# Routed tiles in two parts of 64 slots, taken two tiles to a step

### What does this kernel compute?

```python
routing = jax.nn.softmax(x @ gate_w.T, axis=-1)        # 2048 tokens x 16 experts
topw, sel = jax.lax.top_k(routing, 2)
topw = topw / jnp.sum(topw, axis=-1, keepdims=True)
combine = jnp.zeros((T, E)).at[jnp.arange(T)[:, None], sel].set(topw)
hmid = jax.nn.silu(jnp.einsum('th,eih->tei', x, w1)) * jnp.einsum('th,eih->tei', x, w3)   # h = 512, i = 128
moe_out = jnp.einsum('tei,ehi->th', hmid * combine[:, :, None], w2)
shared = jax.nn.silu(x @ ws_gate.T) * (x @ ws_up.T) @ ws_down.T
out = x + tanh(g_ffn) * (moe_out + sigmoid(x @ shared_gate_w.T) * shared)
```

### What was edited?

A tile has two parts of 64 slots, and each part has its own expert; 40 tiles hold any routing. Both layers of a tile run as two column strips of TensorE's array, 64 columns each: the first part at `tile_position=(0, 0)` with weights addressed by a register, the second at `(0, 64)` with weights that VectorE (w1, w3) and ScalarE (w2) first copy to a fixed place. TensorE takes two tiles to a step, first their transposes, then their layers. The ring of gathered rows has three places, not four, and the table of experts has 80 entries.

```diff
-NT = B * P * TOPK // P + E - 1
+PARTS = 2
+PW = P // PARTS
+NT = -(-(B * P * TOPK // PW + E - 1) // PARTS)
+GROUP = 2
+GROUPS = NT // GROUP
-RING = 4
+RING = 3
...
+        w13_second = [xnT[:, :, u * 2 * I:(u + 1) * 2 * I] for u in range(2)]
...
+            def first_layer(t):
+                u = t % 2
+                need(pe, xgT_saved, t + 1)
+                need(pe, hid_done, t - 1)
+                if t == 0:
+                    need(pe, x1s_done, 1)
+                need(pe, second_w13, t + 1)
+                for c in range(DC):
+                    at = c * P + PW
+                    pe.matmul(bank[4 + u][0:PW, 0:2 * I], xgT[:, u, c * P:at],
+                              w13[:, bass.ds(expert[t] * DC + c, 1), :], start=(c == 0), stop=(c == DC - 1),
+                              tile_position=(0, 0))
+                    mm = pe.matmul(bank[4 + u][PW:P, 0:2 * I], xgT[:, u, at:(c + 1) * P], w13_second[u][:, c, :],
+                                   start=(c == 0), stop=(c == DC - 1), tile_position=(0, PW))
+                mm.then_inc(up_done, 1)
+
+            def second_layer(t):
...
+                need(pe, second_w2, t + 1)
+                pe.matmul(bank[2 + u][0:PW, :], hidT[:, u, 0:PW], w2[:, bass.ds(expert[t], 1), :],
+                          start=True, stop=True, tile_position=(0, 0))
+                pe.matmul(bank[2 + u][PW:P, :], hidT[:, u, PW:P], w2_second[:, u, :],
+                          start=True, stop=True, tile_position=(0, PW)).then_inc(y_done, 1)
+
+            for p in range(GROUPS + 2):
+                for t in group(p):
+                    turn_tokens(t)
+                for t in group(p - 2):
+                    turn_hidden(t)
+                for t in group(p - 1):
+                    first_layer(t)
+                if p == GROUPS + 1:
                     shared_gate(1, 0)
...
+                for t in group(p - 2):
+                    second_layer(t)
...
+            def copy_w2(t):
+                expert = act.value_load(part_expert[0:1, t * PARTS + 1:t * PARTS + 2], min_val=0, max_val=E - 1)
+                need(act, y_done, t - 1)
+                nc.scalar.activation(w2_second[:, t % 2, :], w2[:, bass.ds(expert, 1), :].rearrange("p a n -> p (a n)"),
+                                     ACT.Copy).then_inc(second_w2, 1)
+
+            for p in range(GROUPS + 2):
+                for t, later in zip(group(p - 1) or (None, None), group(p) or (None, None)):
+                    if t is not None:
+                        silu_tile(t)
+                    if later is not None:
+                        save_tokens(later)
+                for t in group(p - 1):
+                    copy_w2(t)
...
+            def copy_w13(t):
+                expert = dve.value_load(part_expert[0:1, t * PARTS + 1:t * PARTS + 2], min_val=0, max_val=E - 1)
+                need(dve, up_done, t - 1)
+                nc.vector.tensor_copy(w13_second[t % 2], w13_of[:, bass.ds(expert, 1), :, :].rearrange(
+                    "p a c n -> p (a c) n")).then_inc(second_w13, 1)
+
+            dve.wait_ge(w13_loaded, 16)
+            for t in (0, 1):
+                copy_w13(t)
+            for p in range(GROUPS + 2):
+                for t in group(p - 2):
+                    save_hidden(t)
+                for t in group(p - 1):
+                    hidden(t)
+                    if t + 2 < NT:
+                        copy_w13(t + 2)
+                if p == GROUPS + 1:
                     low_of_tokens(1)
...
+                for t in group(p - 2):
+                    save_y(t)
```

More of the change, by code:

```diff
@@ L36 @@
 STEPS = B + 7
-RING = 4
+RING = 3
 FLOOR = 0.5 - 0.5 / P
+FLOOR_PART = 0.5 - 0.5 / PW
 def need(eng, sem, value):
@@ L65, in flamingo_block @@
         xs = sb("xs", [P, B, D])
+        xnT_at = nc.sbuf_base
         xnT = sb("xnT", [P, DC, B * P])
@@ L75, in flamingo_block @@
         shared = sb("shared", [P, 4 * D])
-        gathered_at = nc.sbuf_base
         gathered = sb("gathered", [P, RING, D])
@@ L86, in flamingo_block @@
         slot_token = sb("slot_token", [P, NT], I32)
-        tile_expert = sb("tile_expert", [P, NT], I32)
+        part_expert = sb("part_expert", [P, NT * PARTS], I32)
+        w2_second = sb("w2_second", [P, 2, D])
         silu_c = sb("silu_c", [P, 2, I])
@@ L139, in flamingo_block @@
         place = own(B * E)
-        place_k = own(TOPK * B * E).rearrange("p (k n) -> p k n", k=TOPK)
         slot_f = own(TOPK * B).rearrange("p (k b) -> p k b", k=TOPK)
@@ L147, in flamingo_block @@
         slot_hot = logitsT.bitcast(BF16).rearrange("p (n s) -> p n s", n=TOPK * B)
-        tile_hot_f32 = own(3 * D)
+        tile_hot_f32 = own(max(2 * D, TOPK * B * NT))
         tile_hot = tile_hot_f32[:, 0:TOPK * B * NT].bitcast(BF16).rearrange("p (n w t) -> p n w t", n=TOPK * B, w=2)
@@ L151, in flamingo_block @@
         token_f = own(NT)
-        passed = own(NT * E)
-        expert_f = own(NT)
+        iota_s = own(NT * PARTS)
+        passed = own(NT * PARTS * E)
+        place_k = passed[:, 0:TOPK * B * E].rearrange("p (k n) -> p k n", k=TOPK)
+        expert_f = own(NT * PARTS)
         gap = own(2 * B)
@@ L166, in flamingo_block @@
         x_parts = nc.alloc_sbuf_tensor_at("x_parts", [P, 2, DC, MACRO], F32R, offset=experts_at + 3 * 2 * DC * IS * 4)
-        hidT_parts = nc.alloc_sbuf_tensor_at("hidT_parts", [P, 2, 2, MACRO], F32R, offset=gathered_at)
+        xnT_later = nc.alloc_sbuf_tensor_at("xnT_later", [P, DC, B * P], F32R, offset=xnT_at)
+        hidT_parts = xnT_later[:, :, 0:MACRO].rearrange("p (i w) n -> p i w n", i=2)
+        w13_second = [xnT[:, :, u * 2 * I:(u + 1) * 2 * I] for u in range(2)]
         bank = [stack.enter_context(nc.psum_tensor(f"bank{i}", [P, 512], F32)) for i in range(8)]
@@ L216, in flamingo_block @@
             sem(n) for n in ("xgT_done", "xgT_saved", "up_done", "silu_done", "hid_done"))
+        second_w13, second_w2 = sem("second_w13"), sem("second_w2")
         hidT_done, hidT_saved, y_done, y_saved = (sem(n) for n in ("hidT_done", "hidT_saved", "y_done", "y_saved"))
@@ L226, in has, with group @@
             return 0 <= i - back < B
-        def tile_has(t, back):
-            return 0 <= t - back < NT
+        def group(p):
+            return tuple(range(p * GROUP, (p + 1) * GROUP)) if 0 <= p < GROUPS else ()
         @block.sync
@@ L357, in _ @@
                     pool.iota(iota_p, [[1, P]], base=0, channel_multiplier=0, allow_small_or_imprecise_dtypes=True).then_inc(consts_p, 1)
+                    pool.iota(iota_s, [[1, NT * PARTS]], base=0, channel_multiplier=0, allow_small_or_imprecise_dtypes=True).then_inc(consts_p, 1)
                     pool.iota(own_p, [[0, 1]], base=0, channel_multiplier=1, allow_small_or_imprecise_dtypes=True).then_inc(consts_p, 1)
@@ L571, in _ @@
             expert = {}
[L573 to L595, removed]
-                    shared_gate(1, 0)
[L598 to L604, removed]
@@ L606, in _, with turn_tokens, turn_hidden @@
-            for t in range(NT + 2):
-                tile_step(t)
+            def turn_tokens(t):
+                need(pe, fetched[t % RING], t // RING * 16 + 16)
+                need(pe, xgT_saved, t - 1)
+                four_transposes(bank[t % 2], gathered[:, t % RING, :]).then_inc(xgT_done, 1)
+                expert[t] = pe.value_load(part_expert[0:1, t * PARTS:t * PARTS + 1], min_val=0, max_val=E - 1)
+            def turn_hidden(t):
+                need(pe, hid_done, t + 1)
+                need(pe, hidT_saved, t - 1)
+                if t == 1:
+                    need(pe, x1s_done, 2)
+                pe.transpose(bank[6 + t % 2][:, 0:P], hid[:, t % 2, :], ident[:, :]).then_inc(hidT_done, 1)
@@ new lines, in second_layer @@
+            def second_layer(t):
+                u = t % 2
+                need(pe, hidT_saved, t + 1)
+                need(pe, y_saved, t - 1)
+                if t < 2:
+                    need(pe, x1s_done, t + 3)
+                need(pe, second_w2, t + 1)
[3 more added lines that the diff above has]
+                          start=True, stop=True, tile_position=(0, PW)).then_inc(y_done, 1)
@@ L734, in _, with silu_tile, save_tokens @@
                 silu_shared(0, ic)
[L736 to L748, removed]
+            act.wait_ge(experts_done, 1)
+            act.wait_ge(w2_loaded, 16)
+            def silu_tile(t):
+                need(act, up_done, t + 1)
+                need(act, hid_done, t - 1)
+                nc.scalar.activation(silu_c[:, t % 2, :], bank[4 + t % 2][:, 0:I], ACT.Silu).then_inc(silu_done, 1)
+            def save_tokens(t):
+                need(act, xgT_done, t + 1)
+                need(act, up_done, t - 1)
+                nc.scalar.activation(xgT[:, t % 2, :], bank[t % 2][:, :], ACT.Copy).then_inc(xgT_saved, 1)
+            def copy_w2(t):
[11 more added lines that the diff above has]
+                    copy_w2(t)
             def high_of_weights(ic):
@@ L940, in _ @@
```

(40 more changed lines are left out.)

### Where does the old version spend its time?

The page is one execution under the profiler, slowest core; times in us unless marked ns, Lnnn a source line. Parts: engine busy times, 40 slices in busy tenths (PEclk is TensorE's granted clock), DMA queues, the critical chain, the costliest instruction groups (busy, mean ns, idle before and its releaser), DMA issues.

```text
span 479.5 us, 8514 instructions
## 1 busy us (share of the span) xinstructions
PE 440.6 (92%) x2622; PEld 314.4 (66%) x2622; DVE 286.3 (60%) x662; ACT 210.4 (44%) x748; POOL 182.2 (38%) x206
## 2 busy tenths in 40 slices
PE   3588998998999897998999999999999999999996
PEld 2455665666666553444777777777777588888885
DVE  3489889989988728952333333333333777856513
ACT  2869989898898713000222222222222542212211
POOL 2556675766667400030332233223320077740000
PEclk9989999999999998999999999999999999999999
DMA  6424566322311018846455555554553168850202
GB/s 185 135 64 98 165 194 181 108 67 80 99 46 46 24 44 350 352 182 277 122 165 176 159 158 167 176 160 156 168 168 116 69 189 257 262 171 0 87 0 88
DMA packets 29114, 68.47 MB, mean 143 GB/s; under 512 B 5328, under 2 KB 7376, under 8 KB 28816
## 3 DMA queue, kind: packets, MB, share of 16 engines
q1 hardware_dynamic: 22752, 47.23, 27.8%
q0 software_dynamic: 6320, 20.71, 15.4%
HBM read 47.22 MB, written 20.71 MB: 142 GB/s over the span
## 4 chain that ended last, share of the span: by engine, by line
PE 73%; DVE 12%; ACT 8%; issue 3%; DMA 2%; SPq 1%; DVEq 0%; ACTq 0%
PE bank L616 19%; PE bank L587 18%; PE bank L603 8%; PE bank L392 8%; ACT experts L675 6%; PE bank L433 5%; PE bank L501 3%; PE bank L450 3%; PE bank L438 2%; PE bank L485 2%; DMA ws_down<-wc_t 2%; PE bank L492 1%; DVE experts L819 1%; DVE experts L832 1%; DVE oT_parts L837 1%
## 5 line engine op out<-in xcount | busy, mean ns | idle before, releaser
L371 POOL DMA_INDIRECT gathered<-xn_dram,slot_token x47 | 44.6, 950 | 139.1 <-PE bank L392 106.0
L587 PE MATMUL bank<-experts,shared 128*128 x376 | 92.4, 389 | 1.0 <-DVE xs L1036 0.8
L675 ACT ACTIVATE experts<-bank,experts 128x128 f32<-128x128 f32 x256 | 91.8, 414 | 3.2 <-DVE experts L819 3.2
L587 PEld LDWEIGHTS bank<-experts,shared 128*128 128x128 f32 x376 | 67.6, 189 | 25.1 <-issue 17.8
L334 POOL TENSOR_TENSOR experts<-experts 128x512 f32<-128x512 f32 x64 | 66.3, 1046 | 39.5 <-DVE experts L826 39.5
L392 PE MATMUL bank<-ident,experts 128*128 128x128 f32 x384 | 60.3, 289 | 19.1 <-DVE experts L814 9.5
L392 PEld LDWEIGHTS bank<-ident,experts 128*128 128x128 f32 x384 | 45.1, 146 | 40.4 <-DVE experts L814 12.9
L675 ACT ACTIVATION_READ_ACCUMULATOR experts<-bank,experts 128x1 f32 x256 | 65.2, 255 | 0.0
L616 PE MATMUL bank<-x_parts,ws_parts 128*128 128x512 f32 x264 | 61.7, 391 | 0.0
L741 ACT ACTIVATE silu_c<-bank 128x128 f32<-128x128 f32 x47 | 13.0, 278 | 102.2 <-PE bank L587 102.2
L616 PEld LDWEIGHTS bank<-x_parts,ws_parts 128*128 128x128 f32 x264 | 49.6, 188 | 10.7 <-issue 0.5
(11 more groups left out here) (131 smaller groups left out, 609.8 us busy)
## 6 DMA issues: line engine op xcount, KB each, us to landing
y_dram<-shared SPq DMA_DIRECT2D x47, 256.0 KB, 2.9
xs<-x SPq DMA_DIRECT2D x16, 256.0 KB, 3.3
experts<-keys_t SPq DMA_DIRECT2D x64, 64.0 KB, 1.9
xn_dram<-experts SPq DMA_DIRECT2D x16, 256.0 KB, 3.1
experts<-w_t SPq DMA_DIRECT2D x1, 4096.0 KB, 13.9
out<-xs SPq DMA_DIRECT2D x16, 256.0 KB, 3.0
ws_down<-wc_t SPq DMA_DIRECT2D x1, 1024.0 KB, 8.3
experts<-ctx SPq DMA_DIRECT2D x4, 256.0 KB, 4.3
```

The lines of the kernel that those rows point to most:

```text
L371: pool.indirect_dma_start(gathered[:, t % RING, :], None, xn_dram, bass.IndirectOffsetOnAxis(ap=slot_token[:, t:t + 1].bitcast(U32), axis= ...
L587: mm = pe.matmul(bank[4 + v][:, 0:2 * I], xgT[:, v, c * P:(c + 1) * P], w13[:, bass.ds(expert[t - 1] * DC + c, 1), :], start=(c == 0), sto ...
L675: last = nc.scalar.activation(probs[:, h * P:(h + 1) * P], bank[j][:, g * P:(g + 1) * P], ACT.Exp, bias=neg_max[:, h:h + 1], accum_out=row ...
```

### What were the times without the change?

| | before |
|---|---|
| time, median of 3 | 480.22 us (480.06 to 480.32) |
| profiled execution | 481.26 us, its span 479.5 us |
| TensorE busy | 440.6 us (92%) |
| VectorE busy | 286.3 us (60%) |
| ScalarE busy | 210.4 us (44%) |
| GpSimd busy | 182.2 us (38%) |
| chain of waits, share by engine | PE 73%, DVE 12%, ACT 8% |
| granted TensorE clock, 225 to 375 us | 1.00 |

### What was predicted before the run?

TensorE was taken to bound the routed stage: twenty steps of 132.4 us plus 3.6 us at the start make 136.0 against 150.6 us, 14.6 us saved, hence 466 us, range 460 to 474 us.

### What happened to the run time?

Faster: a run takes 3.2% less time than it did.

The changed kernel takes 465.28 us (median of 4, 464.96 to 466.16) against 480.27 us for the kernel before (median of 4), a ratio of 0.9684 with a 95% interval of 0.9659 to 0.9708. The profiled execution took 466.16 us, its span is 464.1 us.

What follows compares the result with a forecast made beforehand.

Steps and rivals of the forecast that it cites:

- Strips overlap: In the routed stage's two layers, a tile's two 64-column strips run at once, a block of strips costing some 0.20 us more.
- The slower outcome that was named, 494 us: Strips overlap poorly at 1.3 times full-array time: 4.0 us a tile, 160 us for the stage; chance of slower 0.07.
- The step of two tiles, 6.62 us: On TensorE in the routed stage, two tiles take 2 x 3.21 + 0.20 = 6.62 us; twenty steps take 132.4 us.
- The change of mode: In each step of two tiles on TensorE, a block of strips costs some 0.20 us more.
- Added work on VectorE and ScalarE: Per step VectorE has about 5.3 us of 6.6, no copy awaited; ScalarE's extra 0.6 us per tile is hidden too.
- The bound of 1.38 us for the weight copy: VectorE's copy of 1,024 elements per partition for each tile takes at most 1.38 us, from 0.69 us for 512.
- The start, 3.6 us: At the routed stage's start, 2.6 us waiting for VectorE and some 1 us for filling pairs add 3.6 us.
- filling the pairs: At the start of the routed stage, filling the pairs of tiles adds some 1 us.
- 136.0: The whole routed stage takes 132.4 + 3.6 = 136.0 us, against 150.6 before.
- The wait for VectorE that was named: Tile 0's first layer waits 2.6 us for VectorE to finish the shared sums and its own copy.
- The gathers, said to come 1 us later: The longer table of parts delays the gathers by about 1 us, covered by the loads and shared work.

### Why was the prediction right?

**The main cause.** The kernel is faster because 40 tiles do the work of 47, at nearly the old price of a tile. Two tiles take 6.56 us where they took 6.42, so the steady state falls from 150.8 to 131.2 us; 4.2 of these 19.6 us are lost around it, and the spans differ by 15.4 us. With 46 tiles of the new kind the kernel took 486.2 us, more than the 480.9 us of the kernel before beside it.

**Strips overlap: right.** The prediction held that the two strips of a tile run at once. It was argued from the attention product, where four strips took 1.06 us for what would be 3.44 in a row. The first layer of a tile takes 1.80 us before and after, the second 0.86. The whole overlap needs the strips to take turns in the program: with the first layer's strips one after the other a step rose from 6.56 to 7.59 us and the kernel to 485.5 us, slower than the 481.0 us of the kernel before beside it. The slower outcome that was named, 494 us from strips that overlap poorly, did not come.

**The step of two tiles, 6.62 us: right within 1%, in part by luck.** Two terms were off and their errors nearly cancel. The change of mode, from whole-array work to strips and back, was put at 0.20 us a step and the pairing at nothing. With whole-array matmuls in the same 40 paired tiles a step took 6.27 us: the mode changes cost 0.29 us, 0.15 into the strips and 0.15 out of them, and the pairing gives 0.15 us back against 6.42. The net was 0.14 us. With one tile to a step, where each tile pays both changes and VectorE's saves come late in some steps, the kernel took 470.5 us.

**Added work on VectorE and ScalarE: right, hidden in the steady state.** The bound of 1.38 us for the weight copy was twice too high; it takes 0.69 us, and VectorE is busy for 3.56 us of a step and not 5.3.

**The start, 3.6 us: the size near by luck, the reason wrong.** This step of the prediction failed. The first layer of tile 0 was said to wait 2.6 us for VectorE's shared sums and its own copy of weights, and 1 us was added for filling the pairs. That copy ends at 225.4 us, while the first layer starts at 229.02 us, against 225.01 before. What it waits for is the fourth gather, for which TensorE is idle 2.1 us: the ring has three places, so this gather was issued at 224.25 us, after tile 0 was turned, and not at 212.61 as with the ring of four, and a pair needs the rows of the next two tiles turned first. Then the granted clock is 0.50 until about 232.2 us. The first layer starts 4.0 us later, the first step takes 0.8 us more, and the last two steps 1.7 us less, 3.1 us in all; measured from 225.0 us, the stage takes 134.3 us and not 136.0.

The wait for VectorE that was named shows where no fourth gather hides it, and it is short: with one tile to a step the first layer waited 0.76 us for the copy and began at 225.6 us, 0.6 later than before. With tile 3 turned behind the first layers of tiles 0 and 1 the first layer began at 226.5 us at a granted clock of 1.00, and the kernel took 462.3 us, 3.0 less; but TensorE then waited 1.9 us for tile 5. A ring of four under pairs was not run, so what the third place costs by itself is not measured.

**The gathers, said to come 1 us later: wrong, and harmless.** The first is issued at 208.33 us against 208.62. The shared work even ends 1.4 us sooner, but the second-layer weights landed at 223.27 us, and TensorE waited idle for them, 1.26 us against 0.17 us of idle there before. The prediction had no such term, nor the 0.9 us by which the stages behind grew: the last second layers are those of two tiles, not one, and stand in the shared work.

**What stays open.** Why the clock fell at the start of the stage. Idle time stood ahead of it each time, but not always the same. In the changed kernel it falls at about 225.4 us, after 1.26 us of idle and three sets of transposes with short gaps, and before the wait for the fourth gather; with whole-array matmuls at about 227.1 us, at the end of that wait; with the strips one after the other already between 224 and 225 us. In the reordered start it does not fall after the same 1.25 us of idle, nor with one tile to a step. Such falls stand in other places too: from about 188 to 191 us the clock was 0.50 in the profiles of the kernel before, of one tile to a step and of the reordered start, but not in that of the changed kernel. And runs of one and the same kernel differ: the mean granted clock was 0.988 to 1.00 in the four of the reordered start, and 0.989 to 0.992 in the four of the changed kernel. Such falls cannot make the 15 us: of seven runs of the kernel before, the one with a mean clock of 1.00 took 480.28 us, the others 480.59 to 482.06. No run took the idle time away. Also open is what holds VectorE's weight copy back with one tile to a step, up to 1.27 us against 0.46 in pairs.

### What carries over to other kernels?

Where padding to whole tiles costs work, two half-width column strips with separate weights can share a tile at no extra matmul time (here 3.60 and 1.72 us for the two layers of two tiles, as with one expert a tile), if their matmuls take turns in the program; count the tiles saved against 0.15 us for each change between whole-array and strip work, and group tiles so that a change is paid for two of them. Grouping takes more buffers at the start: check how many tiles must have arrived before the first layer may begin, since a ring shorter than a pair's look-ahead is paid for there. And when work ahead of a stage gets shorter, look at which load lands last before counting the gain.

### What did the runs show of the hardware that was not expected?

- A matmul of one strip began ahead of earlier matmuls of the other strip in the program: the second strip started after five of eight instructions of the first (305.54 us, where the sixth of the first started at 305.75).
- The price of a change between whole-array and strip work was the same both ways, about 0.15 us: 1.02 against 0.87 us for eight transposes behind strips, 3.60 against 3.46 us for two first layers behind transposes.
- A float32 copy of 1,024 elements within SBUF took 0.69 us on VectorE, one of 512 elements from PSUM 0.68 us.
- From about 225.4 to 232.2 us the granted clock was 0.50 in the changed kernel, with 1.00 on both sides, and strip matmuls of 256 columns then came every 0.42 us in place of 0.21. Where it falls differs from kernel to kernel: the kernel before stood at 1.00 there, and at 0.50 from about 188 to 191 us.
